# A decoder layer with routed experts: an input load moved ahead, a weight split moved back, and the padding loads spread over eight row loads

## The chip, the cores and the metric

The kernel runs on one core of a Trainium2 chip. The metric is the device time of one execution in microseconds, as the median of several runs. The engines of the core are PE (matrix multiply), DVE (vector), ACT (scalar), POOL (GpSimd) and SP, which only issues transfers. Each has its own instruction stream, executed in order; they meet through semaphores. Transfers issued by SP go through one queue, and a transfer moves on the core's 16 DMA engines.

## The reference

```python
# x: (16, 100, 512), ctx: (16, 361, 128), all float32
x = layernorm(x + self_attention(x))      # 32 query heads, 8 key/value heads of 16, rotary embedding, biases
x = layernorm(x + cross_attention(x, ctx))# 16 heads of 32, causal, so that only the first 100 context rows count
x = layernorm(x + experts(x))             # 8 experts of 512x512 with bias, the two best of each token,
                                          # weighted by a softmax over their two gate logits
```

There are 16 batch elements (called batches here) of 100 tokens, 1600 tokens in all. Each token goes to two experts, so there are 3200 (token, expert) rows.

## The kernel before

Precision is kept by splitting each float32 operand into a high part (a copy by ACT into the reduced type) and a low part (the difference, by DVE or POOL) and multiplying in three passes: high by high, low weight by high input, high weight by low input (lines 240 to 242, the helper `three_passes`).

**First part, 19 steps.** Attention is software-pipelined over the batches. In `step(it)` every engine works on batch a = it (input projection to queries, keys and values), b = it-1 (self-attention), c = it-2 (output projection, first layer norm, cross-attention scores), d = it-3 (cross-attention's output) and e = it-4 (gate logits and the routing of rows). The order within a step is written out by hand, separately for each engine. There is one `xT_in` tile for a batch's transposed input; SP's `load_xT(b)` (line 405) may overwrite it when `x_split` has reached b, which means that POOL has taken the low part of the batch before (line 692). On ACT the high part `xT_hi` (line 517) of batch a is made in step a, and in ACT's order it stands ahead of the copies `qT` and `kT` of batch b (lines 554 and 565), with which PE's scores of batch b (line 1131) start.

At the start, before any step, SP issues its loads in this order: the input of the first batch, the four chunks of the QKV weight with the biases and rotary tables between them, seven constants (line 436), the first batch's residual rows `xin` and context `cT_in`, the weights o, xkv and xq, then, after the QKV weight is split, xo, and three small tables (line 445). After these comes its loop over `it`, in which iteration `it` loads the input of batch it+1, so that the second batch's input stands behind all of the above.

The weights are split once. In ACT's step 1 the high part of o is made after the keys' high parts (line 542) and ahead of the queries' copy; that of xkv follows the second queries' copy (line 575). In DVE's step 1 the low part of o (line 898) stands ahead of the first row maximum of the scores (`largest`, line 901) and that of xkv (line 903) behind it.

**Second part, 32 blocks of 128 rows.** Routed rows lie in a table `xg_rows` in HBM, sorted by expert, with each expert's region filled up to full blocks of 128 rows. For block i, SP's `load_rows(i)` (line 467) waits until PE has turned the rows of block i-2 (`xst_done`), and DVE and POOL have taken what they need of block i-3 (`target_ready`, `based`), reads the block's address and loads it into one of three `xs` tiles. PE turns the rows of block i+1 (line 1378), then multiplies block i by its expert's matrix; DVE makes the low part `xsT_lo` (line 1072), sums, ACT scales by the gate, and POOL scatters the result into `yt_rows`.

The first 14 blocks (EARLY) hold rows of the first 14 batches only and can be planned early. The last blocks' plan, and the places at which the experts' last rows end, come from DVE's `plan_sizes`, `plan_ends` and `plan_late` (lines 1020 to 1058), which DVE executes after blocks 3, 4 and 5. With `fill_ready` at 2 SP may write the padding: `pad(e)` (line 463) reads where expert e's rows end and copies 128 blank rows of 264 KB there, HBM to HBM. SP does this for two experts behind each of the row loads 6, 7, 8 and 9. Before the load of block 14 SP waits for all eight pads to have landed (line 484). After the blocks the results are gathered, summed and normalized.

Of the kernel before, what the change touches and what calls it, by code (L numbers as in the profile page):

```python
# [25 lines left out]
B, T, D, P = 16, 100, 512, 128  # L26
# [8 lines left out]
E = 8  # L35
# [21 lines left out]
PAD_AT = 6  # L57
# [4 lines left out]
def build_decoder(nc, x, xT, ctxT, w_qkv, b_qkv, w_o, b_o, w_xkv, w_xq, w_xo, w_gate, w_exp, b_exp,  # L62
                  rope_cos, rope_sin, ident_c, select_c, causal_c, causal_t_c, cross_select_c, expert_ids_c, route_c, first_row_c,
                  plan_c, blank_c, spare_c, tokens_c, ew_rows, xg_rows, yt_rows, out):
    with ExitStack() as ctx:
# [178 lines left out]
        with ExitStack() as attn:  # L244
            def asb(name, shape, dt=F32):
                return sb(name, shape, dt, attn)

            weights = [("qkv", w_qkv, KC, QKVW), ("o", w_o, KC, D), ("xkv", w_xkv, 1, 2 * D),
                       ("xq", w_xq, KC, D), ("xo", w_xo, KC, D)]
            w_order = {name: i for i, (name, *_) in enumerate(weights[1:])}  # L250
            w_hi, w_lo, landing, at = {}, {}, {}, 0
            for n, _, kc, m in weights:
                if at + kc * m > B * D:
                    at = 0
                landing[n] = w_landing[:, at:at + kc * m].rearrange("p (c m) -> p c m", c=kc)
                at += kc * m

            def place_weights(names):
                for n, _, kc, m in weights:
                    if n in names:  # L260
                        w_hi[n] = asb(f"w_{n}_hi", [P, kc, m], F32R)
                        w_lo[n] = asb(f"w_{n}_lo", [P, kc, m], F32R)
# [132 lines left out]
        def live(i):  # L395
            return 0 <= i < B

        with nc.Block() as block:

            @block.sync  # L400
            def _(sp):
# [3 lines left out]
                def load_xT(b):  # L405
                    sp.wait_ge(x_split, b)
                    sp.dma_start(xT_in[:], xT.rearrange("(c p) (b t) -> b p c t", p=P, t=T)[b])\
                      .then_inc(xT_loaded, 16)

                def load_xin(b):  # L410
                    sp.wait_ge(xres_ready, b)
                    sp.dma_start(xin[:], x[b]).then_inc(xin_loaded, 16)

                def load_ctx(b):
                    sp.wait_ge(c_split, b)
                    sp.dma_start(cT_in[:], ctxT.rearrange("p (b t) -> b p t", t=T)[b])\
                      .then_inc(ctx_loaded, 16)

                def split_experts(e):
                    if 0 < e <= E:  # L420
                        sp.wait_ge(ew_low, e)
                        for n, part in enumerate((high_part, raw_part[(e - 1) % 2])):
                            sp.dma_start(ew_rows[e - 1][:, n * KC * D:(n + 1) * KC * D], part.bitcast(F32)).then_inc(ew_saved, 16)
                    if e + 1 < E:
                        if e >= 1:
                            sp.wait_ge(ew_saved, 32 * e)
                        sp.dma_start(raw_part[(e + 1) % 2].rearrange("p (c d) -> p c d", c=KC), chunked(w_exp[e + 1])).then_inc(ew_raw[(e + 1) % 2], 16)
# [6 lines left out]
                            sp.dma_start(dst[:], src).then_inc(rope_loaded, 16)  # L434
                for dst, src in ((ident, ident_c), (bias_o, b_o), (select_in, select_c), (causal_in, causal_c), (causal_t_in, causal_t_c), (cross_select_in, cross_select_c), (route_in, route_c)):
                    sp.dma_start(dst[:], src).then_inc(const_loaded, 16)
                load_xin(0)
                load_ctx(0)
                for n, src, _, _ in weights[1:-1]:
# [7 lines left out]
                for it in range(B):  # L447
                    if it >= SPLIT_FROM - 1:
                        split_experts(it - SPLIT_FROM)
                    if it + 1 < B:  # L450
                        load_xT(it + 1)
                    if it >= 1:
                        load_xin(it)
                        load_ctx(it)
                    if it == 2:
                        sp.wait_ge(w_ready, w_order["xo"] + 1)
                        for dst, src in ((tokens, tokens_c), (plan_in, plan_c)):
                            sp.dma_start(dst, src).then_inc(gate_loaded, 16)
                        sp.dma_start(xg_rows[SPARE:ROWS, :], spare_c).then_inc(spare_cleared, 16)
# [3 lines left out]
                def pad(e):  # L463
                    row = sp.value_load(fill_at[:, e:e + 1], min_val=0, max_val=SPARE - PADS)
                    sp.dma_start(xg_rows[bass.ds(row, PADS), :], blank_c).then_inc(padded, 16)

                def load_rows(i):
                    if i >= 3:
                        sp.wait_ge(xst_done, i - 2)
                        sp.wait_ge(target_ready, i - 2)  # L470
                        sp.wait_ge(based, i - 2)
                    row = sp.value_load(plan[0:1, 1, i:i + 1], min_val=0, max_val=ROWS - BLK)
                    sp.dma_start(xs[i % 3][:], xg_rows[bass.ds(row, BLK), :]).then_inc(xs_loaded[i % 3], 16)
# [5 lines left out]
                for i in range(NBLK):  # L479
                    if i == EARLY:  # L480
                        sp.wait_ge(plan_ready, 4)
                        for n in range(2):
                            sp.wait_ge(scattered[n], 16 * B)
                        sp.wait_ge(padded, 16 * E)
                        sp.wait_ge(spare_cleared, 16)
                    load_rows(i)
                    if i == PAD_AT:
                        sp.wait_ge(fill_ready, 2)
                    if PAD_AT <= i < PAD_AT + E // 2:
                        pad(2 * (i - PAD_AT))  # L490
                        pad(2 * (i - PAD_AT) + 1)
                for i in range(4):
                    sp.wait_ge(y_sent[i], 16 * (NBLK // 4))
                sp.wait_ge(y_done, NBLK)
# [11 lines left out]
            def _(act):  # L506
                def copy(dst, src):
                    return nc.scalar.activation(dst, src, ACT.Copy)  # L508

                def split_weight(n):  # L510
                    act.wait_ge(w_loaded[n], 16)
                    copy(w_hi[n][:], landing[n]).then_inc(w_high, 1)
# [21 lines left out]
                def step(it):  # L534
                    a, b, c, d, e = it, it - 1, it - 2, it - 3, it - 4
                    if live(b):
                        act.wait_ge(roped, b + 1)
                        act.wait_ge(kt_done, b)
                        for dup in range(2):
                            copy(k_parts[:, 0, :, dup, :], qk[:, D:QKW].rearrange("t (h d) -> t h d", d=HD)).then_inc(k_high, 1)  # L540
                        if b == 0:
                            split_weight("o")
                    if live(a) and a > 0:
                        split_x(a)
                    if live(c):
# [17 lines left out]
                    if live(b):  # L563
                        act.wait_ge(kt_done, b + 1)
                        copy(kT[:].rearrange("p a g t -> p (a g t)"), G[2][:, 0:4 * T]).then_inc(kt_read, 1)
                    if live(c):
                        act.wait_ge(self_norm, c + 1)
                        copy(oT_hi[:], oT[:]).then_inc(ot_high, 1)
                        act.wait_ge(xk_done, c + 1)
                        copy(xk_tok[:], G[1][0:T, :]).then_inc(xk_copied, 1)  # L570
# [87 lines left out]
                for it in range(B + DEPTH - 1):  # L658
                    step(it)
# [156 lines left out]
            def _(dve):  # L816
                v = nc.vector

                def low_part(dst, src, hi):
                    return v.tensor_tensor(dst, src, hi.bitcast(F32), ALU.subtract)  # L820

                def split_weight(n):
                    dve.wait_ge(w_high, w_order[n] + 1)
                    low_part(w_lo[n][:], landing[n], w_hi[n][:]).then_inc(w_ready, 1)
# [9 lines left out]
                def largest(dst):  # L834

                    return v.reduce_max(dst, scores4.rearrange("q s (j k) -> q s j k", j=J), AX_X)  # L836
# [40 lines left out]
                def step(it):  # L877
                    a, b, c, d, e = it, it - 1, it - 2, it - 3, it - 4
# [10 lines left out]
                    if live(d):  # L889
# [4 lines left out]
                        dve.wait_ge(pvx_done, d + 1)  # L894
                        dve.wait_ge(ot_split, min(c + 1, B))
                        v.tensor_tensor(oxT[:], G[3][:, 0:XC * T], xrecip[:], ALU.mult).then_inc(cross_norm, 1)
                    if it == 1:
                        split_weight("o")
                    if live(b):
                        dve.wait_ge(s_done, 2 * b + 1)  # L900
                        largest(row_of_strip[:, :, :, 0]).then_inc(s_max, 1)
                    if it == 1:
                        split_weight("xkv")
                    if live(c):
                        dve.wait_ge(wo_done, c + 1)
# [154 lines left out]
                for it in range(B + DEPTH - 1):  # L1060
                    step(it)
# [431 lines left out]
```

## Time and profile before

| | before |
|---|---|
| median of 3 runs | 699.96 us (699.15 to 700.50) |
| profiled execution | 700.26 us, of which the span of the instructions is 698.5 us |
| mean granted TensorE clock | 0.925 of 2.4 GHz |
| busy share: PE, DVE, ACT, POOL | 88%, 67%, 41%, 42% |
| chain that ended last, by engine | PE 72%, POOL 9%, DVE 6%, DMA 4% |

Times are in microseconds from the start of the span. The chain that ended last is the sequence of pieces of work that set the end, followed back from the last instruction: where an engine waited, the chain goes to what released it. A granted clock of 1.00 is 2.4 GHz, one of 0.50 is 1.2 GHz; TensorE knows these two levels here, and values between are means over a stretch in which it changed.

### The profile page before, as it was taken

Reading aid. Unit: us, or ns where it says so; the run is one execution under the profiler, and the core shown is the slowest. Engines: PE = TensorE matmul, PEld = TensorE weight load, DVE = VectorE, ACT = ScalarE, POOL = GpSimd, SP = SyncE. Lnnn points to the kernel's source line nnn. Section 1 sums busy time; section 2 is a strip of 40 time slices with the busy share of each in tenths; the row PEclk is TensorE's granted clock in tenths of the full one; section 3 lists DMA queues with packets and bytes.
Section 4 is the critical chain, followed back from the end, with each engine's and each line's share of the span. In section 5 each row is a group of like instructions: output and inputs, shape, how many; then the busy total and the mean of one; then the engine's idle time right before and its main releaser. Section 6 shows DMA issues by size and latency. Waiting matters only on the chain.

```text
span 698.5 us, 14810 instructions
## 1 busy us (share of the span) xinstructions
PE 611.4 (88%) x5571; PEld 440.8 (63%) x5571; DVE 469.3 (67%) x877; ACT 289.7 (41%) x535; POOL 296.4 (42%) x339
## 2 busy tenths in 40 slices
PE   3588999999999999999999999998886779999600
PEld 2446667676776767667676766766554668888500
DVE  4566677787787778777787777777754474555355
ACT  4355243545535555453554625354221223333214
POOL 2132133333365453645646364332221465777424
PEclk9659999999999999999999999999985899999955
DMA  8400301213042524325153141036089466555295
GB/s 279 141 7 21 126 16 26 85 27 101 13 160 98 209 81 152 149 98 191 56 207 120 54 161 40 14 139 251 26 344 412 127 218 204 174 165 158 104 363 200
DMA packets 40807, 96.32 MB, mean 138 GB/s; under 512 B 16377, under 2 KB 16762, under 8 KB 37378
## 3 DMA queue, kind: packets, MB, share of 16 engines
q1 hardware_dynamic: 33954, 63.44, 27.7%
q0 software_dynamic: 5632, 15.16, 6.3%
q10 hardware_dynamic: 1152, 16.78, 5.8%
q8 instruction: 46, 0.75, 0.4%
q14 instruction: 23, 0.19, 0.1%
HBM read 60.15 MB, written 39.26 MB: 142 GB/s over the span
## 4 chain that ended last, share of the span: by engine, by line
PE 72%; POOL 9%; DVE 6%; DMA 4%; issue 3%; ACT 3%; SPq 2%; ACTq 0%; POOLq 0%
PE banks L240 15%; PE banks L241 14%; PE banks L242 14%; POOL w_landing L751 5%; PE banks L1147 4%; PE banks L1111 4%; PE banks L1121 3%; POOL xg_rows L766 2%; PE banks L1131 2%; PE banks L1214 2%; PE banks L1378 2%; PE banks L1141 2%; PE banks L1137 2%; PE banks L1221 2%; PE banks L1174 2%
## 5 line engine op out<-in xcount | busy, mean ns | idle before, releaser
L836 DVE TENSOR_REDUCE row_max<-banks 100x16 fp32r<-100x1600 f32 x32 | 58.3, 1821 | 17.9 <-PE banks L1131 17.9
L240 PE MATMUL banks<-ew,xsT_hi 128*128 x128 | 54.3, 424 | 0.7 <-POOL columns L787 0.4
L892 DVE RECIPROCAL recip<-banks 128x400 f32<-128x400 f32 x16 | 42.5, 2658 | 17.1 <-PE banks L1214 17.1
L240 PE MATMUL banks<-w_qkv_hi,xT_hi 128*100 128x512 f32 (+1 forms) x128 | 45.7, 357 | 6.8 <-DVE w_qkv_lo L820 6.8
L241 PE MATMUL banks<-ew,xsT_hi 128*128 x128 | 51.3, 400 | 0.0
L744 POOL TENSOR_TENSOR k_parts<-qk,k_parts 100x128 fp32r<-100x128 f32 x32 | 15.6, 510 | 83.6 <-ACT k_parts L508 83.6
L242 PE MATMUL banks<-ew,xsT_lo 128*128 x128 | 51.0, 398 | 0.0
L655 ACT ACTIVATE probs<-banks 100x800 f32<-100x800 f32 x64 | 50.1, 837 | 2.0 <-PE banks L1141 1.2
L681 ACT ACTIVATE ys<-ys,gate 128x512 f32<-128x512 f32 x32 | 23.2, 724 | 65.9 <-DVE ys L1085 63.6
L778 POOL TENSOR_TENSOR ys<-xs,w_landing 128x512 f32<-128x512 f32 x32 | 41.4, 1294 | 11.1 <-DMA yt_rows<-ys,target 6.0
L735 POOL TENSOR_TENSOR rot_c<-qk,cos_t 100x640 f32<-100x640 f32 x16 | 25.5, 1594 | 45.2 <-DVE qk L921 34.4
L797 POOL DMA_INDIRECT yt_rows<-ys,target x32 | 31.3, 979 | 31.4 <-ACT ys L681 26.5
L241 PE MATMUL banks<-w_qkv_lo,xT_hi 128*100 128x512 f32 (+1 forms) x128 | 44.5, 347 | 0.0
L242 PE MATMUL banks<-w_qkv_hi,xT_lo 128*100 128x512 f32 (+1 forms) x128 | 44.1, 345 | 0.0
L970 DVE RECIPROCAL recip<-banks 128x400 f32<-128x400 f32 x16 | 42.3, 2643 | 0.6 <-PE banks L1147 0.6
L1072 DVE TENSOR_TENSOR xsT_lo<-banks,xsT_hi 128x512 fp32r<-128x512 f32 x32 | 22.1, 690 | 23.3 <-ACT xsT_hi L508 23.3
L558 ACT ACTIVATE xprobs<-banks 100x800 f32<-100x800 f32 x32 | 25.1, 835 | 29.6 <-PE banks L1174 29.6
L751 POOL TENSOR_TENSOR w_landing<-w_landing 128x2048 fp32r<-128x2048 f32 x8 | 36.5, 4564 | 0.2
L1085 DVE TENSOR_TENSOR ys<-banks,ys 128x512 f32<-128x512 f32 x32 | 22.1, 692 | 21.4 <-PE banks L242 21.4
L722 POOL TENSOR_TENSOR norms<-norms,columns 100x1 f32<-100x1 f32 x16 | 3.0, 190 | 76.2 <-DVE norms L911 76.2
L836 DVE TENSOR_REDUCE xrow_max<-banks 100x16 f32<-100x1600 f32 x16 | 29.2, 1826 | 8.7 <-PE banks L1163 8.7
L508 ACT ACTIVATE mask_max<-banks 32x400 fp32r<-32x400 f32 x16 | 8.0, 497 | 64.9 <-PE banks L1347 64.9
(229 smaller groups left out, 1727.5 us busy)
## 6 DMA issues: line engine op xcount, KB each, us to landing
ew_rows<-w_landing SPq DMA_DIRECT2D x16, 1024.0 KB, 5.4
ew<-ew_rows ACTq DMA_DIRECT2D x8, 2048.0 KB, 12.8
xs<-xg_rows SPq DMA_DIRECT2D x32, 264.0 KB, 3.1
w_landing<-in_w_exp SPq DMA_DIRECT2D x8, 1024.0 KB, 5.5
xT_in<-in_xT SPq DMA_DIRECT2D x16, 200.0 KB, 4.2
xin<-in_x SPq DMA_DIRECT2D x16, 200.0 KB
first<-yt_rows SPq DMA_DIRECT2D x12, 256.0 KB, 6.0
second<-yt_rows SPq DMA_DIRECT2D x12, 256.0 KB, 6.0
```

The source lines that it names most:

```text
L240: nc.tensor.matmul(out, a_hi, b_hi, start=first, stop=False)
L241: nc.tensor.matmul(out, a_hi, b_lo, start=False, stop=False)
L242: return nc.tensor.matmul(out, a_lo, b_hi, start=False, stop=last)
L655: nc.scalar.activation(probs[:, 4 * gh + 2 * pair:4 * gh + 2 * pair + 2].rearrange("k s j q -> k s (j q)"), scores4[:, 2 * pair:2 * pair + ...
L751: nc.gpsimd.tensor_tensor(part.bitcast(F32R), part, high_part.bitcast(F32), ALU.subtract).then_inc(ew_low, 1)
L778: nc.gpsimd.tensor_tensor(ys[i % 4][:], xs[i % 3][:, 0:D], bias[:, bass.ds(e, 1), :].rearrange("p o d -> p (o d)"), ALU.add)\
L797: nc.gpsimd.indirect_dma_start(out=yt_rows, out_offset=bass.IndirectOffsetOnAxis(ap=target[:, i % 4:i % 4 + 1], axis=0), in_=ys[i % 4][:], ...
L836: return v.reduce_max(dst, scores4.rearrange("q s (j k) -> q s j k", j=J), AX_X)
L892: v.reciprocal(xrecip[:], G[0][:, 0:XC * T]).then_inc(xrecip_done, 1)
L970: v.reciprocal(recip[:], G[2][:, 0:J * T]).then_inc(recip_done, 1)
L1111: last = nc.tensor.transpose(bank[:, k * T:(k + 1) * T], tok[:, k * P:(k + 1) * P], ident[0:T, 0:T])
L1147: last = mm(bank[strip(n), 0:J * T], stationary(n), probs[:, 4 * gh + n].rearrange("k j q -> k (j q)"), start=gh == 0, stop=gh == 1)
```

## The change

Three edits: the load of the second batch's input is issued behind the constants and ahead of the first residual rows; the split of the weight o moves on ACT behind the copy of the first keys and on DVE behind the first row maximum; and SP writes one pad behind each of the row loads 6 to 13.

```diff
                     sp.dma_start(dst[:], src).then_inc(const_loaded, 16)
+                load_xT(1)
                 load_xin(0)
                 load_ctx(0)
...
-                    if it + 1 < B:
+                    if 1 <= it < B - 1:
                         load_xT(it + 1)
...
                     if i == PAD_AT:
                         sp.wait_ge(fill_ready, 2)
-                    if PAD_AT <= i < PAD_AT + E // 2:
-                        pad(2 * (i - PAD_AT))
-                        pad(2 * (i - PAD_AT) + 1)
+                    if PAD_AT <= i < PAD_AT + E:
+                        pad(i - PAD_AT)
...
                             copy(k_parts[:, 0, :, dup, :], ...).then_inc(k_high, 1)
-                        if b == 0:
-                            split_weight("o")
...
                         copy(kT[:].rearrange("p a g t -> p (a g t)"), G[2][:, 0:4 * T]).then_inc(kt_read, 1)
+                        if b == 0:
+                            split_weight("o")
...
-                    if it == 1:
-                        split_weight("o")
                     if live(b):
                         dve.wait_ge(s_done, 2 * b + 1)
                         largest(row_of_strip[:, :, :, 0]).then_inc(s_max, 1)
                     if it == 1:
+                        split_weight("o")
                         split_weight("xkv")
```

PAD_AT is 6, E is 8 and B is 16.

## Rows read from the trace of the kernel before

**Rows 1.** The page: granted clock in 40 equal slices, in tenths (9 is 0.9 or more).
```profile
PEclk9659999999999999999999999999985899999955
```
**Rows 2.** The chain, 0 to 70 us: start, length, what.
```profile
17.88 6.52 DMA xT_in<-in_xT
```
**Rows 3.** The timeline, 0 to 16 us: start, length, engine, line, operation.
```profile
4.22 1.03 POOL L692 TENSOR_TENSOR xT_lo<-xT_in,xT_hi 128x400 fp32r<-128x400 f32 x1 [2.96 <-ACT xT_hi L508]
...
7.65 0.37 SPq L412 DMA_DIRECT2D xin<-in_x  x1
...
12.93 0.31 ACT L508 ACTIVATE ident_r<-ident 128x128 fp32r<-128x128 f32 x1 [2.17 <-DMA probs<-in_route]
```
**Rows 4.** The timeline, 17 to 35 us.
```profile
17.89 0.49 ACT L508 ACTIVATE k_parts<-qk 100x128 fp32r<-100x128 f32 x2
...
18.29 1.89 ACT L508 ACTIVATE w_o_hi<-w_landing 128x2048 fp32r<-128x2048 f32 x1
...
19.72 1.05 PE L1121 MATMUL banks<-ident_r,k_parts 100*128 100x100 f32 x4
20.22 2.29 DVE L820 TENSOR_TENSOR w_o_lo<-w_landing,w_o_hi 128x2048 fp32r<-128x2048 f32 x1 [1.31 <-ACT w_o_hi L508]
24.41 0.54 ACT L508 ACTIVATE xT_hi<-xT_in 128x400 fp32r<-128x400 f32 x1 [4.23 <-DMA xT_in<-in_xT]
...
25.24 0.50 ACT L508 ACTIVATE kT<-banks 128x400 fp32r<-128x400 f32 x1
...
25.88 0.91 PE L1131 MATMUL banks<-kT,qT 32*100 32x100 f32 x16 [5.11 <-ACT kT L508]
...
27.62 0.71 PE L240 MATMUL banks<-w_qkv_hi,xT_hi 128*100 128x512 f32 x1
...
29.34 1.23 DVE L820 TENSOR_TENSOR w_xkv_lo<-w_landing,w_xkv_hi 128x1024 fp32r<-128x1024 f32 x1 [0.67 <-ACT w_xkv_hi L508]
...
31.80 1.83 DVE L836 TENSOR_REDUCE row_max<-banks 100x16 fp32r<-100x1600 f32 x1 [1.24 <-PE banks L1131]
...
33.85 0.55 PE L1270 MATMUL banks<-ident_r,row_max 100*128 100x100 f32 x4
```
**Rows 5.** Transfers: tiles, queue, count, KB each, microseconds from issue to landing.
```profile
xs<-xg_rows SPq DMA_DIRECT2D x32, 264.0 KB, 3.1
...
xg_rows<-in_blank SPq DMA_DIRECT2D x8, 264.0 KB, 4.2
...
w_landing<-in_w_o SPq DMA_DIRECT2D x1, 1024.0 KB, 8.3
```
**Rows 6.** The chain in the second part, from 556 us.
```profile
566.88 5.20 DMA xs<-xg_rows
...
573.09 0.66 PE banks L240
...
577.69 0.44 PE banks L1378 x4
...
596.90 0.44 PE banks L1378 x4
```
**Rows 7.** The timeline of SP and DVE, 562 to 587 us.
```profile
563.66 1.93 SPq L465 DMA_DIRECT2D xg_rows<-in_blank  x2
...
563.66 0.61 SPq L465 DMA_DIRECT2D xg_rows<-in_blank  x1
...
569.99 0.68 DVE L1072 TENSOR_TENSOR xsT_lo<-banks,xsT_hi 128x512 fp32r<-128x512 f32 x1
...
572.83 0.15 DVE L1069 COPY gate<-xs 128x1 f32 x1 [0.65 <-issue]
...
586.85 0.34 SPq L473 DMA_DIRECT2D xs<-xg_rows  x1
```
**Rows 8.** Stretches of 1 us: busy PE, PEld, DVE, ACT, POOL; PEclk, DMA share, GB/s.
```profile
568.00:569.00 1.00, 0.66 (x3) 0.19 (x2) 0.96 (x2) 0.00 (x0) 0.83 (x2) 1.00 0.73 256
...
574.00:575.00 1.00, 1.00 (x4) 0.81 (x3) 0.14 (x1) 0.00 (x0) 0.79 (x2) 0.50 0.75 213
```

## The prediction

> **What bounds the kernel now.** I read the page first. The chain that ended last lies on PE for most of the span; the granted clock is below full in a few slices at the start, around 500 to 580 us, and in the final gather [rows 1]. So a few stretches are not set by PE's work, and the question is whether the edits touch them. The chain of waits in order of time, then the timeline, shows two such places.
>
> At the start, the chain goes through SP's issues of the three small tables and then through the second batch's input, issued at 17.88 and landed 6.52 us later [rows 2]. ACT waits 4.23 us for it and makes xT_hi at 24.41. Only then come the copies of the first batch's queries and keys, since these stand behind it in ACT's order: kT at 25.24, PE's scores at 25.88 after 5.11 us of idleness. The keys had been turned by PE at 19.72 + 1.05 = 20.77 [rows 4]. ACT's order, not data, couples the first batch's scores to the second batch's input.
>
> In the second part, the chain leaves PE once after the blocks have begun: for the rows of block 7, issued at 566.88, landed 5.20 us later [rows 6]. PE ends block 5 at 568.67 (the 0.66 us busy in the stretch from 568) [rows 8], can't turn block 7's rows, and begins block 6 at 573.09, 4.42 us later; that block runs at half clock and the next turn comes at 577.69 [rows 6]. SP was late because it had waited for the fill counts and then written two pads, from 563.66 to 565.59 [rows 7].
>
> **The load of the second batch's input.** It moves to SP's place at 7.65, where xin is issued now. Its wait, the first batch's split on POOL, ends at 4.22 + 1.03 = 5.25, so SP does not stop there. The constants ahead of it had landed by 12.93 [rows 3]; 200 KB more behind them, about a fifth of the weight o that took 8.3 us with all that was queued around it [rows 5], puts its landing at 13.5 to 15. ACT wants it when the keys' high parts are done, 17.89 + 0.49 = 18.38 [rows 4]: over 3 us to spare. Everything behind it moves by one issue (0.37 us) and its transfer, which I bound by 0.4 and 2 us: o, issued some 0.8 behind xin's place and so landed at 16.8 before, then lands at 17 to 19, wanted at 21.3 (below); xin and the context are wanted later still, xo and xq after 30. The cost of the move is 0; without that cover it would be up to 2 us, once.
>
> **ACT's new order.** Keys' high parts end at 18.38, xT_hi (0.54) at about 18.9, the queries' copy after PE's first turn, which is done a microsecond ahead of the second, the keys' copy after the second, 20.77: kT from 20.8 to 21.3 (0.50). PE starts 0.14 after it, as before (25.74 to 25.88): 21.4 in place of 25.88, 4.48 us sooner. With o's split left where it is, 1.89 us from 18.4, xT_hi would end at 20.8 and queries and keys at 21.7: moving it is worth only about 0.4 us. Behind kT it runs from 21.3 to 23.2, while PE does the scores (0.91) and the second turn, to about 23.3, so the second queries' copy is not held.
>
> **DVE's new order.** Scores end at 22.3, so the row maximum (1.83) ends at 24.2; the low part of o (2.29) at 26.5, that of xkv (1.23) at 27.7, and the second maximum (1.83) at 29.5. Before, the low part of o had been done in the hole, by 22.5; now it stands in the path between the two maxima. PE's side: the projections begin at 27.62 - 4.48 = 23.1 and, with the second scores among them, would reach the turn of the maxima at 33.85 - 4.48 = 29.4 [rows 4]. The two arrive together, at 29.4 and 29.5. What decides between them is the clock: PE was at half until about 30.5 of the old time line, and if the rise comes an us later in its work, half of it, 0.5, is lost. Ends: 4.35 (DVE sets it) and 3.5 (PE a little late, and once more in the next step). If the clock came up earlier, DVE still bounds it. Taken: 3.9 us. From there on each step hangs on the step before it, and the transfers in it are issued on those steps' semaphores, so I let the whole gain pass to the end.
>
> **The pads.** With one pad, SP is free at 563.66 + 0.61 = 564.3. From the end of a pad to the row load's issue it took 566.88 - 565.59 = 1.29 [rows 6, 7]. So block 7's load goes out at 565.6 in the old time line, 1.3 sooner. Landing takes between 3.1, the median of 32, and the 5.20 of this one [rows 5, 6]; with one pad ahead instead of two I take 4.0: landed at 569.6 (ends 568.7 and 570.8). PE wanted it at 568.67. What is late next is DVE: the low part of block 6's rows is made at 569.99 and ends at 570.67, because DVE does the plan's long reductions ahead of it [rows 7]. So block 6 begins at about 570.75, 2.34 us sooner (1.6 sooner if the rows land at the late end, since the turn, 0.44, and some 0.3 to the first matmul follow). The second effect is the clock. Block 6 took 577.69 - 573.09 = 4.60 [rows 6], of which the stretch from 574 is at 0.50 [rows 8]; at full clock a period is 3.2 us (six periods between the turns at 577.69 and 596.90 [rows 6] are 19.2), less 0.44 for the turn, so 2.77: 1.83 more. With PE idle some 2 us, partly filled by a turn, in place of 3.45, I think the clock more likely to stay than not. For block 7 the low part follows from 572.83 and ends near 573.7 [rows 7], PE wants it at 573.95: just in time. Sum: 4.2, ends 1.6 and 4.2; taken 4.2.
>
> The Trainium skill (TensorE: Matmul & The Clock Gate, Part 4: PE-mode transpose) says that transposes don't count as busy for the clock gate in the way that matmuls do. By that rule the turn in the gap does not help to hold the clock, and the second half of the gain is lost; no row here separates the two, since the old gap holds both kinds.
>
> The later pads cost SP about 1.2 us behind each of the loads 10 to 13, inside a period of 3.2 us, and the loads are early there by several us: block 13's load is issued at 586.85 and turned around 593.7. The one new wait is before block 14's load. The last pad goes out at 586.85 + 0.35 + 0.8 = 588.0 and lands 4.2 later (3.2 to 4.7), at 592.2; behind the waiting SP stands only this load, issued about 0.8 later at 593.0, landed 3.1 later at 596.1; PE turns it at 596.90 [rows 5 to 7]. Cost 0, with 0.8 us to spare; at 4.7 and 5.2 it lands at 598.7, and PE stands 1.8 us.
>
> **Sum.** 3.9 + 4.2 = 8.1 us off the profiled 700.26 gives 692.2; the median of the runs is 0.3 below the profiled execution, so 691.9.
>
> **Rivals.**
> The clock falls in the shortened gap all the same: 3.9 + 2.4 = 6.3, 693.7. For it: the gap lies just before a stretch at 0.50 now [rows 8], and about 2 us of it stay. Against: it is 1.4 us shorter and has the turn in its middle.
> Only one of the two places pays: either block 14's load is late by 1.8 us and with it the clock (another 1.8) while the rest holds, or the start's gain is given back by a later step: 696. For it: the margin of 0.8 us; against: the wait is on a transfer with a narrow spread.
> The change does nothing of weight, because the start's 4 us are absorbed where the expert weights stream in at 500 to 540 us and SP sends rows on a plan; there the transfers start on the steps' own events, which speaks against it: 699 to 700.
> Slower: the shift of all later steps against the clock's own rhythm makes it fall in steps where it holds now. A fall costs what it costs in block 6, 1.8 us; from 5 more falls on the change loses, and with one in every second step of sixteen (8, 14.4 us) it ends at 706. Against it: between slice 5 and slice 27 of the page the clock never drops below 9 tenths [rows 1], and three runs lie within 1.4 us.
>
> **How the numbers follow.** Forecast, 691.9, with its own range 690 to 693: 0.45. Clock falls, 693.7: 0.26. One place only, 696: 0.13. More than forecast (the clock rises earlier in the first steps, 689): 0.07. Nothing: 0.04. Slower: 0.05. A difference of 0.2%, 1.4 us, is about what can be told from none. The range of 689.5 to 696.5 leaves out the last cases and half of the extra gain. Faster 0.91, same 0.04, slower 0.05.
>
> **What would show it.** In the profile after: the input's load issued near 7.65 and its high part on ACT right behind the keys' at 18.4; scores at 21.4; the turn of the maxima at 29.4 to 30; o's low part between the two maxima. Block 7's row load behind a single pad, PE's gap before block 6 about 2 us and ended by DVE's low part; clock 1.00 in it; no gap before the turn of block 14. The prediction is wrong if the gap at block 6 stays over 3 us, if SP stands at the wait for the pads so long that PE waits for block 14, or if PE's gap at 21 us appears again in step 2.

## The result, and the profile after

| | before | after |
|---|---|---|
| median | 699.77 us (4 runs, 699.15 to 700.50) | 692.81 us (4 runs: 691.13, 700.57, 694.48, 689.89) |
| profiled execution, its span | 700.26 us, 698.5 us | 691.13 us, 689.3 us |
| mean granted clock | 0.925 | 0.928 |

The ratio of the times is 0.9886 (95% interval 0.9842 to 0.993); it leaves out the run at 700.57, a disturbed one. In two more sessions with six executions each, the same kernel gave 0.9848 (0.9809 to 0.9886) and 0.9867 (0.9827 to 0.9906). By these ratios the change is worth 1.1 to 1.5%, 8 to 11 us; the medians of the three sessions differ by 7.0, 8.6 and 8.8 us. The forecast was 8.1 us, and 691.9 us for the time. The ratios here and below are taken from the record; they are not simply one median divided by the other.

**The page.** The granted clock in 40 slices, after; it answers to [rows 1]. The low slices are still those at the start, near the first blocks and at the end.

```profile
PEclk9659999999999999999999999999985799999855
```

**The start.** Timeline after, in order of time (start and duration in us, engine, line, operation, out<-in, count, and in brackets the idle time before it with what ended it); it answers to [rows 3, 4].

```profile
8.07 0.43 SPq L407 DMA_DIRECT2D xT_in<-in_xT  x1
...
13.92 0.31 ACT L508 ACTIVATE ident_r<-ident 128x128 fp32r<-128x128 f32 x1 [2.24 <-DMA probs<-in_route]
...
19.22 0.52 ACT L508 ACTIVATE xT_hi<-xT_in 128x400 fp32r<-128x400 f32 x1
...
20.65 1.05 PE L1120 MATMUL banks<-ident_r,k_parts 100*128 100x100 f32 x4
...
21.74 0.50 ACT L508 ACTIVATE kT<-banks 128x400 fp32r<-128x400 f32 x1 [0.35 <-PE banks L1120]
22.14 1.90 ACT L508 ACTIVATE w_o_hi<-w_landing 128x2048 fp32r<-128x2048 f32 x1
...
22.39 0.91 PE L1130 MATMUL banks<-kT,qT 32*100 32x100 f32 x16 [0.69 <-ACT kT L508]
...
25.09 2.28 DVE L820 TENSOR_TENSOR w_o_lo<-w_landing,w_o_hi 128x2048 fp32r<-128x2048 f32 x1
27.29 1.22 DVE L820 TENSOR_TENSOR w_xkv_lo<-w_landing,w_xkv_hi 128x1024 fp32r<-128x1024 f32 x1
28.42 1.82 DVE L836 TENSOR_REDUCE row_max<-banks 100x16 fp32r<-100x1600 f32 x1
30.30 0.65 PE L1269 MATMUL banks<-ident_r,row_max 100*128 100x100 f32 x4
```

The input's high part stands behind the keys' with no idle time ahead of it, so its load had landed. kT waits for PE's turn of the keys, not for ACT, and PE idles 0.69 us before the scores, not 5.11 [rows 4]. Between the two maxima stand the low parts of o and xkv. The second maximum ends at 28.42 + 1.82 = 30.24, and PE's last projection ends just where the turn begins, at 30.30, with no idle time recorded before it.

**The blocks.** SP, DVE and PE around block 6, after; these answer to [rows 6, 7].

```profile
558.80 0.61 SPq L466 DMA_DIRECT2D xg_rows<-in_blank  x1
560.28 0.36 SPq L474 DMA_DIRECT2D xs<-xg_rows  x1
...
561.64 2.21 DVE L1041 TENSOR_TENSOR passed<-w_landing 1x288 f32<-1x288 f32 x1
...
564.91 0.68 DVE L1071 TENSOR_TENSOR xsT_lo<-banks,xsT_hi 128x512 fp32r<-128x512 f32 x1
...
563.88 0.42 PEld L1377 LDWEIGHTS banks<-ident,xs 128*128 128x128 f32 x4 [0.51 <-DMA xs<-xg_rows]
563.88 0.66 PE L1377 MATMUL banks<-ident,xs 128*128 128x128 f32 x4
565.80 0.49 PE L240 MATMUL banks<-ew,xsT_hi 128*128 x1 [1.26 <-DVE xsT_lo L1071]
...
568.70 0.60 PE L1377 MATMUL banks<-ident,xs 128*128 128x128 f32 x4
```

One pad goes ahead of block 7's load at 560.28. Its rows land just as block 5 ends: PE's matmuls of block 5 end at 563.80, and the turn begins at 563.88. PE's weight load for the turn did wait 0.51 us for the rows, so they were not early; PE itself lost some 0.2 us at most, since the turn starts 0.47 us behind the start of the last matmul where 0.23 is usual. What PE waits for next is DVE's low part, 1.26 us, and that sets the start of block 6. The stretches around it (start and end; share of one core; busy share and count of PE, PE's weight loads, DVE, ACT, POOL; granted clock; share of the DMA engines; GB/s):

```profile
564.00:565.00 1.00, 0.54 (x4) 0.30 (x4) 0.98 (x5) 0.00 (x0) 0.71 (x1) 1.00 1.07 316
565.00:566.00 1.00, 0.20 (x1) 0.20 (x2) 1.00 (x2) 0.00 (x0) 0.00 (x0) 1.00 0.75 250
566.00:567.00 1.00, 1.00 (x5) 0.83 (x5) 1.00 (x4) 0.71 (x2) 0.29 (x1) 1.00 1.17 385
```

The clock stays at 1.00, 2.4 GHz, through the gap and behind it; in [rows 8] it was at 0.50 there.

**Where the 9.13 us between the two profiled executions lie.** I cut both traces at the same instructions: kT of batches 0, 3 and 15 on ACT, and PE's turns of the rows of blocks 6, 8 and 13.

| stretch | before | after | less |
|---|---|---|---|
| start of the span to the first kT | 25.24 | 21.74 | 3.50 |
| first kT to that of batch 3 | 84.12 | 81.21 | 2.91 |
| to that of batch 15 | 361.01 | 361.07 | -0.06 |
| to the turn of block 6's rows | 94.88 | 96.37 | -1.49 |
| to the turn of block 13's rows | 28.28 | 24.33 | 3.95 |
| rest | | | 0.32 |

The two places that the change touches give 3.50 + 3.95 = 7.45 us. The other 1.7 us lie where nothing was edited, and seem mostly to follow the clock: before has a stretch at half clock in step 3 (0.50 from 82 to 85), behind an idle PE (busy share 0.13 from 80 to 81), and after has none there; after, in turn, has the longer stretch at half clock between batch 15 and block 6, 20.5 us against 17.1.

### The profile page after: what moved, and what is told of

The parts are those of the page before. It is cut to its first block, busy times and chain, and to the rows that moved or that the text cites. A ratio compares the mean times of both kernels' runs of the same rounds, so it can differ in the third digit from the quotient of the medians.

```text
span 689.3 us, 14810 instructions
## 1 busy us (share of the span) xinstructions
PE 609.8 (88%) x5571; PEld 439.6 (64%) x5571; DVE 468.8 (68%) x877; ACT 289.6 (42%) x535; POOL 296.4 (43%) x339
## 4 chain that ended last, share of the span: by engine, by line
PE 74%; POOL 9%; DVE 6%; issue 3%; ACT 3%; DMA 3%; SPq 1%; ACTq 0%; DVEq 0%; POOLq 0%
PE banks L240 15%; PE banks L242 14%; PE banks L241 14%; POOL w_landing L751 5%; PE banks L1110 4%; PE banks L1146 4%; PE banks L1120 3%; POOL xg_rows L766 2%; PE banks L1130 2%; PE banks L1213 2%; PE banks L1377 2%; PE banks L1140 2%; PE banks L1136 2%; PE banks L1220 2%; PE banks L1173 2%
```

## The experiments

The theory: the start gains because the input's load no longer holds ACT, and the blocks gain because one pad is ahead of block 7's load, which saves the gap and the clock behind it; each by itself. Rivals: one of the two alone carries it; the split of o carries the start; the start's gain is given back by a later step; the last pads hold block 14. All of the landmarks below are read as in the table above; "constants" is when ACT makes ident_r, behind the last of the constants' loads.

| kernel | constants | idle before the scores | first kT to batch 3's | turn 6 to 8 | turn 6 to 13 |
|---|---|---|---|---|---|
| before | 12.93 | 5.11 | 84.12 | 12.28 | 28.28 |
| after | 13.92 | 0.69 | 81.21 | 8.31 | 24.33 |
| start_only | 14.68 | 0.69 | 86.36 | 11.30 | 28.47 |
| pads_only | 16.01 | 3.89 | 86.23 | 8.27 | 24.35 |
| input_only | 15.50 | 0.76 | 80.86 | 12.53 | 28.55 |
| splits_only | 15.60 | 3.83 | 85.54 | 11.22 | 28.28 |
| after_again | 14.85 | 0.69 | 82.25 | 8.31 | 24.50 |
| after_beside | 15.36 | 0.69 | 84.07 | 8.36 | 24.39 |
| pads_later | 14.54 | 0.69 | 82.34 | 8.29 | 24.31 |
| plan_four | 13.26 | 0.69 | 85.17 | 7.57 | 24.21 |
| four_and_later | 12.46 | 0.69 | 86.02 | 6.43 | 23.94 |
| four_last_early | 16.09 | 0.69 | 84.26 | 6.44 | 24.81 |
| warm | 15.25 | 0.69 | 83.33 | 11.34 | 27.36 |
| warm_best | 14.32 | 0.69 | 81.88 | 6.43 | 26.26 |

### The two places, one at a time

start_only is after with the old pads:

```diff
-                    if PAD_AT <= i < PAD_AT + E:
-                        pad(i - PAD_AT)
+                    if PAD_AT <= i < PAD_AT + E // 2:
+                        pad(2 * (i - PAD_AT))
+                        pad(2 * (i - PAD_AT) + 1)
```

> The two edits at the start alone (the second batch's input loaded early, the weight o split later); the pads stay two behind each of the row loads 6 to 9. Theory (the two places are independent, and each gain passes to the end): the scores of the first batch start about 3.5 to 4.5 us sooner, the end comes 3.5 to 4.9 us sooner, about 695.5; PE's gap before block 6 stays at 4.4 us with half clock behind it. Rival (the gain at the start is eaten or made by where the clock falls later, and the whole is the pads'): within 1.4 us of before.

pads_only is before with the new pads, the same lines the other way round.

> One pad behind each of the row loads 6 to 13, nothing else changed. Theory: PE's gap before block 6 shrinks from 4.4 to about 2.1 us, ended by the low part on DVE, the clock stays at 1.00 in block 6, and the end comes about 4 us sooner, 695.7. If the clock falls in the gap in some executions, these lie at 697.5. Rival (the start's edits made it all): no change.

Measured on the same chip against 29 runs of before (median 701.72): start_only 700.03, ratio 0.9954 (0.9925 to 0.9984); pads_only 699.36, 0.9953 (0.9924 to 0.9981). By the ratios that is some 3.2 us each, a little under the 3.5 to 4.9 and the 4 that were expected; by the medians it is only 1.7 and 2.4, where the whole change gives 8.6 in the same session. So neither alone carries the change, but the size of each is uncertain by more than a microsecond. Each trace shows its own mechanism only. start_only, PE's scores in the timeline, and in its chain of waits (start, duration, what) the rows of a later block, block 10, that came late behind two pads:

```profile
25.03 0.91 PE L1131 MATMUL banks<-kT,qT 32*100 32x100 f32 x16 [0.69 <-ACT kT L509]
```

```profile
582.68 4.01 DMA xs<-xg_rows
...
586.73 0.66 PE banks L1378 x4
```

pads_only, ACT and PE at the start, and the chain at block 6, where DVE and not a transfer is the last:

```profile
27.46 0.54 ACT L507 ACTIVATE xT_hi<-xT_in 128x400 fp32r<-128x400 f32 x1 [3.01 <-DMA xT_in<-in_xT]
...
28.93 0.91 PE L1130 MATMUL banks<-kT,qT 32*100 32x100 f32 x16 [3.89 <-ACT kT L507]
```

```profile
571.92 2.21 DVE passed L1041
...
575.26 0.61 DVE xsT_lo L1071
```

### The load without the split, the split without the load

input_only is before with the early load alone:

```diff
+                load_xT(1)
                 load_xin(0)
...
-                    if it + 1 < B:
+                    if 1 <= it < B - 1:
```

> The second batch's input loaded early, the weight o still split ahead of the queries' copy on ACT and ahead of the first maximum on DVE, pads as before. Theory of the prediction: worth about 0.4 us less than with the split moved at the first scores, so the end comes 3.1 to 4.5 us sooner, 695.9. Rival: the moved split costs more than it gives, since it puts 2.3 us of DVE between the two maxima; then this kernel is as fast as start_only or faster, and the turn of the second maxima comes no later than in it.

Measured: 699.13, ratio 0.9959 (0.9926 to 0.9992), against 0.9954 with the split moved as well. In its timeline ACT does o's high part first and the input's behind it:

```profile
22.60 1.90 ACT L509 ACTIVATE w_o_hi<-w_landing 128x2048 fp32r<-128x2048 f32 x1
24.41 0.52 ACT L509 ACTIVATE xT_hi<-xT_in 128x400 fp32r<-128x400 f32 x1
25.84 0.91 PE L1132 MATMUL banks<-kT,qT 32*100 32x100 f32 x16 [0.76 <-ACT kT L509]
```

PE idles 0.76 us in place of 0.69: the split's move is worth 0.07 us at the scores here. The rival of this run, that the moved split costs what it gives or more, is not excluded: the two kernels' times are not told apart, and the turn of the second maxima comes at 34.09 here and at 34.15 in start_only.

splits_only is the other half of the start's edits, `split_weight("o")` behind kT on ACT and behind the first `largest` on DVE, the load late as before.

> The weight o's split moved on ACT and DVE, the second batch's input loaded late as before, pads as before. Theory: xT_hi still waits for the input and holds the copies behind it, so PE's gap before the first scores stays at 4 to 5 us and nothing is gained; DVE has 2.3 us more between the two maxima, and the turn of the second comes up to 0.5 us later. Rival (the moved split was what freed the copies): the gap is below 1.5 us here too.

Measured: 702.43, ratio 0.9997 (0.9966 to 1.0029), no difference. ACT waits for the input as before, the longer for having no split to do:

```profile
26.93 0.54 ACT L508 ACTIVATE xT_hi<-xT_in 128x400 fp32r<-128x400 f32 x1 [4.76 <-DMA xT_in<-in_xT]
...
28.39 0.91 PE L1130 MATMUL banks<-kT,qT 32*100 32x100 f32 x16 [3.83 <-ACT kT L508]
```

The gap of 3.83 us lies just under the 4 to 5 that were expected. So the load carries the start: its gain appears without the split's move, and the move alone gives none.

### The change again

> The changed kernel once more, for its spread (its four executions lay between 689.9 and 700.6, those of before between 699.2 and 700.5). If the spread is the kernel's own, 5 more rounds show it again, and start_only or pads_only shows which edit brings it; if it came from outside, the executions lie between 690 and 694.

Measured: 693.16 (689.11 to 695.08), ratio 0.9848.

> The changed kernel beside the three that follow, on the same chip, so that they can be compared with it: 1.0 to 1.5% faster than before. Steps 4 to 15 take 361 us as in every kernel so far; what its executions differ by lies in the first loads and in steps 1 to 3.

Measured: 694.48, ratio 0.9867. The gap before the scores and the stretch from turn 6 to turn 8 repeat to 0.05 us in all three traces of after; the constants' arrival (13.92 to 15.36) and the steps up to batch 3 (81.2 to 84.1) don't. The singles' ratios, 0.9954 and 0.9953, multiply to 0.9907, just above the upper edge of after_again's interval (0.9809 to 0.9886), and each of the two has an interval of its own of 0.003 to either side: the two halves add up within the scatter, or fall short of the whole. Which, these runs don't tell.

### Pads one block later

The pads start behind load 7, so that block 7's load has none ahead of it; they end with one behind each load up to 11, two behind 12 and one behind 13.

```diff
-PAD_AT = 6
+PAD_AT = 7
...
-                    if PAD_AT <= i < PAD_AT + E:
+                    if PAD_AT <= i < PAD_AT + 6:
                         pad(i - PAD_AT)
+                    if PAD_AT + 5 <= i < PAD_AT + 7:
+                        pad(i - PAD_AT + 1)
```

> The changed kernel, but no pad ahead of block 7's row load: the pads stand behind the row loads 7 to 12, with two behind 12 and one behind 13. Theory (after the change DVE's low part of block 6, late because of the plan, is what PE waits for, no longer the rows): the rows of block 7 are there before PE asks, the gap before block 6 is still ended by the low part and block 6 starts no sooner: turn of block 6 to turn of block 8 stays at 8.3 us, time as the changed kernel within 0.3 us. Rival (rows and their transfers still set it): the gap closes and the two turns come within 6.4 us, 1.9 us less.

Measured: 695.59, ratio 0.9886 (0.9841 to 0.9931). Its session had no run of the changed kernel; the interval overlaps those of after_again and after_beside, so the times tell nothing here and the trace has to. Turn 6 to 8 takes 8.29 us, as with the pad ahead: at block 6 DVE is the last, and taking the pad away doesn't help. At block 14 the chain now shows the rival of the prediction:

```profile
583.40 4.16 DMA xg_rows<-in_blank
...
588.48 2.81 DMA xs<-xg_rows
```

SP waits for the last pad, then loads, and the turns of blocks 14 and 15 come 3.92 and 4.13 us behind the ones before them, where a period is 3.2. From turn 6 to 15 it takes 32.36 us, after 30.74: the late end costs 1.6 us. In after the last pad is issued at 578.89 and lands 3.8 us later; block 14's load goes out at 583.61 and lands 2.7 us later, at 586.3, and PE turns its rows at 587.93 without a wait.

### DVE's plan in smaller pieces

The long comparison and the two products behind it go one block apart, so that block 6's low part doesn't stand behind all of them:

```diff
                     if i == 4:
                         plan_ends()
                     if i == 5:
+                        plan_passed()
+                    if i == 6:
+                        plan_steps()
+                    if i == 7:
                         plan_late()
```

> The changed kernel with DVE's plan in smaller pieces: the 2.2 us comparison behind block 5's sum, the two products behind block 6's, the late plan behind block 7's, where all of it stood behind 4 and 5. Theory: the low part of block 6 is ready in time, the 1.3 us for which PE waits for it go, and the two turns come within 7.0 us or less; about 1.3 us sooner than the changed kernel, 691.5 in a chip where that has 692.8. Rival: the comparison only moves its hole to block 7, and the sum from the turn of block 6 to that of block 10 stays as it is.

Measured: 694.59, ratio 0.988 (0.9846 to 0.9915). Turn 6 to 8 falls to 7.57, 0.74 less, but turn 6 to 13 is 24.21 and to 15 30.63, within 0.12 of after: it is given back. DVE's timeline shows a wait behind block 6, for a scatter of results on POOL's queue, and the turn of block 9 comes 3.84 us behind that of block 8, where a period is 3.2:

```profile
568.11 0.44 DVE L1043 TENSOR_TENSOR passed<-w_landing 1x288 f32<-1x288 f32 x1
569.92 0.15 DVE L1072 COPY gate<-xs 128x1 f32 x1 [1.37 <-DMA yt_rows<-ys,target]
```

> Both of the former. If rows and plan each hold part of the gap, this one alone has a period of 3.2 us through blocks 5 to 8, and is 1.5 to 1.9 us faster than the changed kernel; if the plan alone holds it, it is as plan_four.

four_and_later has both edits. Measured: 696.58, ratio 0.9899 (0.9852 to 0.9946), so the 1.5 to 1.9 us were not gained. Turn 6 to 8 is 6.43, two full periods, but turn 6 to 15 is 32.56: the turns of blocks 14 and 15 come 4.07 and 4.55 us behind the ones before them, behind the last pads again, and the turn of block 9 comes 4.09 us behind that of block 8.

four_last_early keeps PAD_AT at 7 and the four pieces and puts two pads behind load 11 and two behind 12, none behind 13.

> four_and_later with the last pads two behind row load 11 and two behind 12, so that the wait ahead of block 14's load is over sooner. Theory (in four_and_later SP stood for the last pad, issued at 583.5, and block 14's and 15's turns came 1.7 us late): from the turn of block 6 to that of block 15 it takes 30 to 30.5 us where four_and_later took 32.6 and the changed kernel 30.7; about 0.5 to 1 us faster than the changed kernel. Rival (the wait is for something else): as four_and_later.

Measured: 694.60, ratio 0.9887 (0.9845 to 0.9929). Turn 6 to 8 took 6.44, to 15 31.85, where 30 to 30.5 was expected. In its chain other transfers are late, two of them here:

```profile
570.08 6.59 DMA yt_rows<-ys,target
...
587.81 3.70 DMA xs<-xg_rows
```

What block 6 gains, up to 1.9 us, is always lost again before block 15.

### PE kept busy while it waits at the start

Idle matmuls into a spare bank, 22 ahead of PE's wait for the constants in step 0 and 7 in step 1 ahead of the wait for the exponentials; the output does not use them.

```diff
+                def keep_clock(n):
+                    for _ in range(n):
+                        mm(G[2], w_hi["qkv"][:, 0, 0:P], w_hi["qkv"][:, 0, 0:4 * P], start=True, stop=True)
...
+                    if it == 1:
+                        keep_clock(7)
...
+                        keep_clock(22)
```

> The changed kernel with 22 idle matmuls (results unused) behind PE's first projection and 7 in step 1 between the two halves of the transposed scores, where PE has nothing to do. Theory (the spread of steps 1 to 3, and with it of the whole, is TensorE's clock, which falls in these holes): the half-rate stretch at 17 to 27 us goes or shortens and steps 1 to 3 take 80 us or less, where they took 81.2 to 86.4; 2 to 5 us faster than the changed kernel, and closer together. Rival (the spread comes from transfers in these steps): no change, or slower by what the idle matmuls last, up to 3 us.

Measured: 692.03, ratio 0.9848 (0.9813 to 0.9884), executions 700.98, 692.31, 692.48, 691.75, 691.27, 691.38; after_beside in the same session gave 0.9867 (0.9827 to 0.9906), so no gain is shown. Five of the six lie within 1.2 us of each other, as the expectation's theory would have it, but the execution that was profiled is the sixth, so no trace shows why. In it step 1 (from the first kT to the next) went through in 21.0 us, where after took 22.6, but the clock fell near its end and step 2 took 33.7, where after took 30.1. Most telling is block 7, for the same pad ahead as in after. The chain, then the stretches:

```profile
565.49 6.29 DMA xs<-xg_rows
...
587.63 5.42 DMA xg_rows<-in_blank
...
593.98 2.77 DMA xs<-xg_rows
```

```profile
570.00:571.00 1.00, 0.00 (x0) 0.00 (x0) 0.92 (x4) 0.00 (x0) 0.00 (x0) 1.00 0.53 184
...
573.00:574.00 1.00, 1.00 (x3) 0.81 (x4) 0.13 (x2) 0.41 (x1) 0.09 (x1) 0.50 0.86 315
```

The rows took 6.29 us to land, where after's took 3.6. PE idled 2.79 us for them, the clock fell as it does before the change, and turn 6 to 8 took 11.34 us: 3.0 of the gain were gone. The last pad took 5.42 us and block 14 waited, 0.46 us. The forecast's first rival, the fall of the clock, and a small part of its second, the wait at block 14, are thus real, in one trace of the ten that have a single pad, or none, ahead of block 7; why these transfers took so long was not tried.

> warm and four_last_early in one. If both theories hold, the sum of their gains: 3 to 6 us faster than the changed kernel, the fastest of all.

warm_best joins warm and four_last_early. Measured: 694.23, ratio 0.987 (0.9824 to 0.9915); steps to batch 3 took 81.88, turn 6 to 8 6.43, but turn 6 to 15 33.29. The 3 to 6 us that were expected did not come, and no version is clearly below after.

## Why the prediction was right

Measured 692.81 us, forecast 691.9 with its own range of 690 to 693: both waits shrank as forecast, and at block 6 the successor that was named is the one that remains. That the medians agree within 0.9 us is in part luck, since executions of the changed kernel lie between 689.11 and 696.30 us.

**The early load.** Right. Issued at 8.07 (7.65 forecast), no wait on it, idle time before the scores down by 5.11 - 0.69 = 4.42 (4.48). Nothing behind it was late: o's high part had its weight at 22.14, xkv's low part at 27.29.

**The split.** Its cover and its place in DVE's order were right; its worth was put at 0.4 us and measured 0.07 at the scores. The step that failed added up the listed durations of ACT's copies; they overlap in the records. In input_only the split, the input's high part and the queries' copy together took 25.21 - 22.60 = 2.61 us to kT's start, where their durations (1.90, 0.52, 0.48) sum to 2.90; and the keys had been turned at 24.03 + 1.05 = 25.08, so kT began 0.13 behind them, where it begins 0.04 behind them in after.

**The second maxima.** The two arrive together, as forecast: DVE at 30.24, PE at 30.30. Which of them sets the turn can't be read off; the chain stays on PE, and the turn itself takes 0.66 us in it, against 0.40 before, which may be a short wait for DVE. The turn comes at 30.30, forecast 29.4 to 29.5, but the keys' turn already stands 0.93 us later than before (20.65, not 19.72), behind constants that landed later; less that it is 29.37. The clock rose 4.9 us behind kT (0.70 in the stretch from 26), before 5.3 us behind it (0.73 from 30): the 0.5 us that I took off for a late rise were not lost.

**The size of the start's term.** 3.9 forecast, 3.50 in the two profiles, 4.42 at the scores. The missing 0.93 is the later arrival of the first transfers. It can't be laid to the change: they are ahead of the moved load in SP's order, and kernels with the old order have them at 12.93, 15.60 and 16.01. The forecast took one execution's arrival for a constant. Counted from the constants, the first kT comes 12.16 to 12.31 us later in the three traces with the late load and 7.82 to 9.71 in the nine with the early one (warm and warm_best, which have idle matmuls there, left out). So the early load is worth 2.5 to 4.5 us up to the first kT, by trace; what sets the spread among the nine was not tried.

**Block 6.** Right, and by the named successor: DVE's low part last. The rows landed 3.6 us behind their issue (4.0 taken), just in time for the turn and with nothing to spare, as PE's weight load shows. Block 5 ends 4.87 us sooner than before (563.80 against 568.67), and the forecast start of block 6, 570.75, less that is 565.88; it began at 565.80. The clock stayed, so the whole term came: 12.28 - 8.31 = 3.97, forecast 4.2. By the rule of the Trainium skill (TensorE: Matmul & The Clock Gate, Part 4: PE-mode transpose) I had held it possible that the turn in the gap does not help and the clock's half is lost. It was not lost: the clock stayed at 1.00 in all nine traces in which PE did not idle for block 7's rows, and fell in all five in which it did, for 2.61 to 3.73 us (before, start_only, input_only, splits_only, warm). The rule is not refuted by that: no run takes the turn out of the gap.

**Block 14.** Right at 0 for this order: last pad at 578.89, block 14's load at 583.61. The margin was 1.6 us, from 586.3 to 587.93, twice the 0.8 of the forecast. It is thin all the same: in pads_later the last pad goes out 4.5 us later (583.40), and that costs 1.6 us.

**The sum.** 8.1 forecast, 7.45 at the two places, 9.13 between the two executions. The 1.7 us between lie in untouched steps. Kernels with the early load took 80.9 to 86.4 us from the first kT to batch 3's, the three with the late one 84.1 to 86.2; whether the early load also helps here a little can't be told from one trace each. The rival "given back by a later step" falls: from batch 3 to 15 every trace took 361.0 to 361.2.

**What the prediction got wrong** is the scatter. It had three runs of before within 1.4 us and took 0.2% as what can be told; 29 runs of before, the three highest left out, spread over 10 us (695.18 to 705.55). The range held by the mechanism, and not by that number.

## What to carry to other kernels

When an in-order engine stands in the chain between two pieces of work that share no data, look for the transfer that it waits for, and move its issue: the early load alone gave the start's gain, and the rearranged computation without it gave none. A row of bulk copies on the queue that also feeds the bound engine is best spread one to a period, but its last piece has a deadline, and shifting the row by a single period cost 1.6 of the 3.95 us that spreading it had gained. Before costing a shortened wait, name what is late next: here that was a low part on DVE, and it gave the forecast to 0.1 us, and it told beforehand why taking away the pad ahead of block 7's load would bring nothing.

## What the runs showed of the hardware

**Three things scatter and one does not.** Over the traces the first loads arrive between 12.5 and 16.1 us whatever stands behind them; the steps up to batch 3 take 80.9 to 86.4 us, in the traces that were looked at by how often the clock falls to 1.2 GHz behind an idle PE; the 264 KB of block 7 land in 3.4 to 3.6 us behind one pad in five traces and in 6.3 in the sixth. The twelve steps after batch 3 take 361.0 to 361.2 us in all of them.

**A small operation on DVE took five times its time.** The comparison of 1x288 elements took 2.21 us in after and 2.23 in before, and 0.44 in plan_four, a block later. POOL's timeline in after:

```profile
562.24 1.29 POOL L778 TENSOR_TENSOR ys<-xs,w_landing 128x512 f32<-128x512 f32 x1
```

DVE's operation (561.64 to 563.85) ends 0.3 us behind POOL's (563.53). In pads_later it does too:

```profile
564.37 2.23 DVE L1043 TENSOR_TENSOR passed<-w_landing 1x288 f32<-1x288 f32 x1
```

with POOL's from 564.98 to 566.29. In plan_four no tensor operation of POOL runs beside the comparison, but one does (572.49 to 573.83) beside the second product behind it, which takes 0.44 us in after and here ends 0.3 us behind POOL's once more:

```profile
572.60 1.54 DVE L1050 TENSOR_TENSOR passed<-passed,w_landing 1x288 f32<-1x288 f32 x1
```

The Trainium skill (SBUF — State Buffer, "SBUF: two separate sides") says that a DVE operation with two SBUF inputs and a GpSimd operation that reads SBUF exclude each other on a shared port pair, and that the one that starts first has it to its end. The long durations agree with the exclusion; the order does not in after and pads_later, where DVE's record starts 0.6 us ahead of POOL's, and does in plan_four, where it starts 0.1 us behind. That this is the cause was not tried by a run of its own. It matters, because these 1.8 us are more than the 1.26 that PE waits for DVE at block 6.
